# Attention block on one core: the order of TensorE's work inside a block of two key tiles

## What was changed

In a block, TensorE issued the maxima and the scores, then the side product, then (blocks 2 and 3) the group norm's small product, then (blocks 1 and 5) the key totals, then the values. After the change it issues the maxima and the scores, the key totals, the values, the side product, and the group norm's small product last. The instructions, their waits and the order of the other engines are unchanged.

```diff
@@ -525,6 +525,16 @@
                     scores(t, par, u + 1)
                     if measured:
                         max_tile(n + 1, of_max[0], of_max[1], of_max[2] + 1)
+                    if b == 1 and before:
+                        key_totals(t - 1, 1, n + 2)
+                    if b == 5:
+                        key_totals(t, 0, n + 2 if measured else t.at(2 * LT, 2 * LT))
+                    if b > 0:
+                        values(t, par, u - 2)
+                        values(t, par, u - 1)
+                    elif before:
+                        values(t - 1, 1 - par, 2 * LT - 2)
+                        values(t - 1, 1 - par, 2 * LT - 1)
                     if side_groups(t)[b]:
                         target, group = side_groups(t)[b]
                         if group in (K1, K0):
@@ -539,16 +549,6 @@
                             group_product(t + AHEAD)
                         else:
                             group_spread(t + AHEAD)
-                    if b == 1 and before:
-                        key_totals(t - 1, 1, n + 2)
-                    if b == 5:
-                        key_totals(t, 0, n + 2 if measured else t.at(2 * LT, 2 * LT))
-                    if b > 0:
-                        values(t, par, u - 2)
-                        values(t, par, u - 1)
-                    elif before:
-                        values(t - 1, 1 - par, 2 * LT - 2)
-                        values(t - 1, 1 - par, 2 * LT - 1)
```

## What the kernel has to compute

```python
# x (16, 512, 32, 32), NUM_GROUPS 32, nh 8, hd 64, L 1024
h = group_norm(x, norm_w, norm_b)
qkv = jnp.einsum('oc,bcl->bol', qkv_w, h.reshape(B, C, L)) + qkv_b[None, :, None]
qkv = jnp.transpose(qkv.reshape(B, 3, nh, hd, L), (1, 0, 2, 4, 3))
q, k, v = (qkv[0], qkv[1], qkv[2])
attn = jax.nn.softmax(jnp.einsum('bnqd,bnkd->bnqk', q, k) * hd ** (-0.5), axis=-1)
h = jnp.einsum('bnqk,bnkd->bnqd', attn, v)
h = jnp.transpose(h, (0, 1, 3, 2)).reshape(B, C, L)
h = jnp.einsum('oc,bcl->bol', proj_w, h) + proj_b[None, :, None]
return h.reshape(B, C, H, W) + x
```

## The kernel as it stood

| | before |
|---|---|
| time, median of 3 (lowest, highest) | 3860.03 us (3859.37, 3860.68) |
| profiled execution, its own time | 3859.13 us |
| its span | 3857.3 us |
| granted clock of TensorE, mean | 0.996 |
| busy: PE | 3694.1 us (96%) |
| busy: POOL | 2601.8 us (67%) |
| busy: DVE | 1979.4 us (51%) |
| busy: ACT | 1792.2 us (46%) |
| share of the chain that ended last: PE, DVE, ACT | 82%, 7%, 5% |

### Its profile

The page is one execution under the profiler, slowest core; times in us unless marked ns, Lnnn a source line. Parts: engine busy times, 40 slices in busy tenths (PEclk is TensorE's granted clock), DMA queues, the critical chain, the costliest instruction groups (busy, mean ns, idle before and its releaser), DMA issues.

```text
span 3857.3 us, 69851 instructions
## 1 busy us (share of the span) xinstructions
PE 3694.1 (96%) x25900; PEld 1580.7 (41%) x25900; DVE 1979.4 (51%) x2380; ACT 1792.2 (46%) x2129; POOL 2601.8 (67%) x1279
## 2 busy tenths in 40 slices
PE   2899999999999999999999999999999999999997
PEld 1344344344344344344444444444444444444442
DVE  7554555555554555555555555555555555555442
ACT  1354444444444444444444444444444444444443
POOL 1477766766766767766766667667766767766664
PEclk9999999999999999999999999999999999999999
DMA  2001111111111111111111111111111111110102
GB/s 89 15 15 29 37 40 37 37 34 44 37 32 45 38 32 45 37 32 46 37 32 45 38 32 40 42 31 38 45 31 37 45 32 37 43 33 26 34 26 72
DMA packets 181603, 145.95 MB, mean 38 GB/s; under 512 B 121056, under 2 KB 121312, under 8 KB 181216
## 3 DMA queue, kind: packets, MB, share of 16 engines
q1 hardware_dynamic: 181216, 140.99, 12.4%
HBM read 106.05 MB, written 34.08 MB: 36 GB/s over the span
## 4 chain that ended last, share of the span: by engine, by line
PE 82%; DVE 7%; ACT 5%; issue 3%; POOL 2%; DMA 1%; SPq 0%; DVEq 0%; POOLq 0%; ACTq 0%
PE pv L477 18%; PE side L396 9%; PE side L398 8%; PE side L397 8%; PE maxes L443 7%; PE score L459 5%; PE score L465 5%; PE score L463 5%; PE score L461 5%; PE side L408 3%; PE side L410 3%; PE side L409 3%; DVE neg_max L825 2%; ACT q_hi L599 2%; DVE stats L699 2%
## 5 line engine op out<-in xcount | busy, mean ns | idle before, releaser
L929 POOL TENSOR_TENSOR key_sums_all<-key_sums_all,prob_all 128x1024 f32<-128x1024 f32 x768 | 1810.0, 2357 | 853.9 <-ACT prob_all L617 816.5
L825 DVE TENSOR_REDUCE neg_max<-maxes 128x2 f32<-128x1024 f32 x1018 | 1245.3, 1223 | 946.3 <-PE maxes L443 935.3
L617 ACT ACTIVATE prob_all<-score,exp_bias 128x1024 f32<-128x1024 f32 x1024 | 1085.8, 1111 | 1098.0 <-PE score L465 1097.4
L477 PE MATMUL pv<-prob_all,v 128*64 128x512 f32 x4096 | 986.9, 603 | 4.1 <-ACT o_raw L622 4.1
L926 POOL TENSOR_TENSOR key_sums_all<-prob_all 128x1024 f32<-128x1024 f32 x128 | 301.3, 2354 | 315.2 <-ACT prob_all L617 315.2
L443 PE MATMUL maxes<-k_hi,q_hi 64*128 64x512 f16 x2036 | 405.1, 394 | 59.3 <-DVE neg_max L825 27.4
L477 PEld LDWEIGHTS pv<-prob_all,v 128*64 128x64 f32 x4096 | 259.9, 136 | 463.4 <-issue 445.1
L459 PE MATMUL score<-q_hi,k_hi 64*128 64x512 f16 x2048 | 390.7, 377 | 0.0
L463 PE MATMUL score<-q_hi,k_lo 64*128 64x512 f16 x2048 | 390.6, 376 | 0.0
L465 PE MATMUL score<-m_rows,m_weights 64*128 64x512 f16 x2048 | 390.6, 376 | 0.0
L461 PE MATMUL score<-q_lo,k_hi 64*128 64x512 f16 x2048 | 390.6, 376 | 0.0
(11 more groups left out here) (113 smaller groups left out, 3894.3 us busy)
## 6 DMA issues: line engine op xcount, KB each, us to landing
denom<-inverse_sums SPq DMA_DIRECT2D x256, 128.0 KB, 3.1
x_res<-in_x SPq DMA_DIRECT2D x128, 256.0 KB, 3.2
out_y<-y_tile SPq DMA_DIRECT2D x128, 256.0 KB, 2.8
x_norm<-in_x SPq DMA_DIRECT2D x58, 512.0 KB, 3.5
m_rows<-neg_cols SPq DMA_DIRECT2D x256, 1.0 KB, 2.0
z_cols<-z_rows SPq DMA_DIRECT2D x256, 2.0 KB, 2.0
prob_all<-in_L_conv_qkv_w SPq DMA_DIRECT2D x3, 1024.0 KB, 12.1
o_hi<-in_x SPq DMA_DIRECT2D x4, 512.0 KB, 4.8
```

Source lines behind the costliest of these rows:

```text
L477: mm = pe.matmul(pv[D * h : D * h + D, :], v[par][:, kt, D * h : D * h + D], prob[u % SLOTS][:, h, :], start=(kt == 0), stop=(kt == LT - 1))
L617: act.activation(prob[u % SLOTS], score[u % 2][:], ACT.Exp, bias=exp_bias[:, 0:1], scale=SCALE).then_inc(s_exp, 1)
L825: dve.tensor_reduce(neg_max[qh][:, :, j, kh], bank[:], AX_X, ALU.max, negate=True).then_inc(s_maxed, 1)
L929: pool.tensor_tensor(acc, acc, prob[u % SLOTS], ALU.add).then_inc(s_pool, 1)
```

## Expected

TensorE, busy 96% of the span at full clock, was taken to bound the steps; waits of 2.8 + 2.8 + 2.7 + 1.9 + 0.5 + 1.4 = 12.1 us a step, about 750 us, gave 4600 us, range 4480 to 4690.

## Measured

The kernel now needs 18.9% more time.

The kernel took 4590.77 us in place of 3860.36 us: the ratio is 1.189, with a 95% interval of 1.188 to 1.191. It is 730 us slower, within the stated range.

What follows compares the result with a forecast made beforehand.

Steps and rivals of the forecast that it cites:

- That TensorE bounds the steps at full clock: Whole kernel: TensorE is busy 96% of the span at full clock, so all added waits lie on its path.
- The totals' wait for the reduction: Blocks 1 and 5: key totals right behind the second maxima wait for their reduction, 1.4 us, twice a step.
- The wait for ScalarE's copy of the totals: Block 2: first maxima wait for the copy, queued behind two side product activations, then VectorE holds the second maxima; 2.8 us lost.
- ahead of block 6: After block 5's totals: same chain, one activation less but the normalisation on VectorE; estimated 2.7 us a step.
- The wait of block 3's maxima for `g_mean`: Block 2's values no longer cover the chain from side product to `g_mean`, so block 3's maxima wait 1.9 us more.
- Block 3's small product: Block 3: the group norm's product has a short chain, an estimated wait of about 0.5 us a step.
- The reductions behind VectorE's reading of the side product: Blocks 1, 7 and 0: reductions stand behind VectorE's side bank reading, which ends closer to them; estimated 1.4 us a step together.
- The sum: All waits on TensorE's path together: 12.1 us a step, less in first and last steps, about 750 us over 64 steps.
- The other side that the prediction named: Readers of `maxes` catch up and values free ScalarE's output copy sooner: nothing lost, about 3850 us; faster 0.01, same 0.02.

## Review

### Why the prediction was right in its sum, and where two of its steps missed

**The main cause.** The change put the side product last in a block, right ahead of the next block's maxima. ScalarE and VectorE read the side product, and behind it in the same in-order queues stand the copy of the key totals, the copy of the group mean and the reductions that free the shared bank `maxes`. Values and totals, 2.8 us in block 1 and 1.9 in block 2, used to run on TensorE in that time. Shown: with TensorE's new order kept and only the two readers' queues rearranged, so that VectorE reads the side product after the next reduction and ScalarE copies the totals ahead of it, the time fell from 4590.8 to 4028.5 us, by 562 us, where the change had cost 730. Some 35 us of the 562 are a gain beyond the change, as waits of 0.30 and 0.50 us a step that the old order had fell to 0 and 0.25; the old kernel held 0.8 us a step of such waits, so the rearranged queues by themselves can explain no more than some 50 us. The main part of what is left is the other wait the change opened: the totals now come right behind the second maxima and wait 1.40 us for their reduction, twice a step, about 180 us over 64 steps. With the totals alone moved the kernel was 242 us slower, with the values alone 439.

**That TensorE bounds the steps at full clock: half right.** It does bound them, but the clock did not stay. In the changed kernel single stretches of a step run at half of it. Stretches of its trace around block 2 (columns: stretch, its length, PE busy, granted clock; a wait of 2.11 us ended at 2236.09, one of 2.36 us at 2247.20):

```profile
2225.00:2237.00 12.00, 7.86 (x46) 1.00 0.00 0
2237.40:2240.40 3.00, 3.00 (x14) 0.50 0.04 1
2240.80:2247.30 6.50, 4.14 (x22) 1.00 0.04 3
2247.60:2250.80 3.20, 3.20 (x18) 0.50 0.05 1
```

**The totals' wait for the reduction, forecast at 1.4 us twice a step: right.** The trace has 1.40 us, both times.

**The wait for ScalarE's copy of the totals, forecast at 2.8 us in block 2: right; ahead of block 6, forecast at 2.7 us: wrong, it was 1.4.** In block 2 TensorE waited 2.11 us for the copy and 0.85 for VectorE, where it had waited 0.30: 2.7 more. The prediction took the same for the next block after the other totals, because VectorE's normalisation stands there between the side product and the reduction, and had held it for 2.1 us. Kernel before, block 5: GpSimd's two additions to the sums over the keys and, begun under them, VectorE's normalisation:

```profile
2013.39 4.80 POOL L929 TENSOR_TENSOR key_sums_all<-key_sums_all,prob_all 128x1024 f32<-128x1024 f32 x2 [2.92 <-ACT prob_all L617]
...
2016.62 2.12 DVE L729 TENSOR_SCALAR x_norm<-x_norm,g_mean,rstd 128x1024 f32<-128x1024 f32 x1
```

Kernel after, the same block, with GpSimd idle from 2057.64 to 2061.44:

```profile
2056.48 1.16 POOL L939 TENSOR_TENSOR o_lo<-o_raw,o_hi 128x512 f16<-128x512 f32 x1
...
2058.77 0.41 PE L443 MATMUL maxes<-k_hi,q_hi 64*128 64x512 f16 x2 [1.27 <-ACT z_rows L627]
2058.93 0.80 DVE L729 TENSOR_SCALAR x_norm<-x_norm,g_mean,rstd 128x1024 f32<-128x1024 f32 x1
```

The normalisation took 0.80 us in place of 2.12, and that is the 1.3 us by which the term was too big, about 80 us over 64 steps. (The row's 1.27 us counts from the modelled end of the matmul before; from start to start the blocks grew by 1.4.) The later side product had moved it out from under GpSimd's additions. The Trainium skill, GPSIMD Engine Reference, "8. Key points", says that GpSimd shares its SBUF interfaces with VectorE and contends with its instructions in a 2-port mode or with two SBUF inputs. The two traces agree with it; that it is this interface was not isolated. The traces say more exactly what is lost: in the old kernel the normalisation ended 0.55 us after the end of GpSimd's addition that ran when it began, and so it did in every kernel where it was held (last section).

**The wait of block 3's maxima for `g_mean`, VectorE's copy of the group mean, forecast 1.9 us more: right.** It went from 0.50 to 2.36 us. **Block 3's small product, forecast 0.5: too big.** Its wait came to 0.3 us. **The reductions behind VectorE's reading of the side product, forecast 1.4: close,** as block 1 grew by 0.8 us for it and blocks 0 and 7 by about 0.2 each.

**The sum.** 2.8 + 2.7 + 1.4 + 1.9 + 0.3 + 1.2 = 10.3 us is what a step at full clock grew by, from 58.1 to 68.4 us. The mean step, with the clock and the loop's turns in it, grew by 12.2 us, from 58.2 to 70.4, which meets the forecast 12.1 by other terms. The forecast 12.1 us would have given 750 us; 10.3 us give some 640. What made the total right after all is what the prediction did not have. The clock that was not granted is 110 us (0.024 of 4586) in place of 15 (0.004 of 3857), up to 95 us, part of which falls into waits anyway. The five turns of the loop add about 16 us (last section). So a term some 80 us too big and a clock loss of up to 95 us that the sum did not have stood against each other, and the closeness of 4600 to 4590.8 is partly luck.

**The other side that the prediction named,** readers that catch up at no cost and a time of about 3850 us, did not occur: in the order of their queues each reads the side product first. How much that matters showed when one reader was moved. With ScalarE's copy of the totals alone put ahead of its reading of the side product nothing of the waits came back, as VectorE's queue held the same end, and the kernel took 4689.1 us, 98 more, which the lower granted clock (0.955 in place of 0.976) accounts for. With VectorE's copy of the group mean alone put ahead, 2.1 us of wait a step went and 1.0 came back at the next reduction: the kernel became 72 us faster, where 120 had been expected.

### What to carry to other kernels

When a long product is moved next to a shared bank's next use, list for each engine that reads that product what stands behind it in its queue; every bank freed there is late by the product's whole chain. Before a wait is priced as gone, ask which queue ends second: moving one copy ahead in ScalarE's queue cost 98 us, moving one in VectorE's gave 72, rearranging both queues 562. And price a duration from the trace together with what ran beside it, as a reordering also moves that away.

### What the runs showed of the hardware that was not expected

- **The clock fell after waits of two to three microseconds, and the grouping of the waits went with how often.** With nearly the same wait in block 2 of a step, once as 2.11 and 0.85 us with scores between, once as 3.02 us in one piece, the mean granted clock was 0.976 and 0.955, and the kernels 98 us apart. Where the longest wait inside a step was 1.40 us it stayed at 0.996. A granted clock of 0.50 showed as values of 3.68 us in place of 1.94. The two levels seen are 1.00 and 0.50, that is 2.4 and 1.2 GHz. The Trainium skill, TensorE: Matmul & The Clock Gate, "Part 1: The HAM clock gate", names a cold state at 1.2 GHz and a warm one at 2.4 GHz. The traces, all of one core, show these two levels and no other.
- **A VectorE normalisation of 128x1024 float32 took 0.80, 1.49, 2.11, 2.34 or 2.85 us,** its medians in the eight kernels (0.80 in four of them). It took 0.80 where GpSimd was idle, and also where GpSimd's operation ended 0.17 us after its start. In the four kernels where it took longer, it ended 0.55 us after the end of the GpSimd operation that ran when it began, whatever its own start. With the values alone moved, GpSimd's operation ended at 1864.19 us and the normalisation at 1864.73:

```profile
1863.03 1.16 POOL L939 TENSOR_TENSOR o_lo<-o_raw,o_hi 128x512 f16<-128x512 f32 x1
1863.24 1.49 DVE L729 TENSOR_SCALAR x_norm<-x_norm,g_mean,rstd 128x1024 f32<-128x1024 f32 x1
```

  It took 2.85 where GpSimd's pair of additions began 0.06 us before it, and that pair took longer as well, 5.11 in place of 4.78 us (timeline of the kernel with both queues rearranged):

```profile
2038.41 5.11 POOL L935 TENSOR_TENSOR key_sums_all<-key_sums_all,prob_all 128x1024 f32<-128x1024 f32 x2 [3.17 <-ACT prob_all L617]
2038.47 2.85 DVE L729 TENSOR_SCALAR x_norm<-x_norm,g_mean,rstd 128x1024 f32<-128x1024 f32 x1
```

- **At each of the five turns of the loop VectorE stood idle for 2.7 to 3.6 us in the kernel after, and 1.8 to 2.6 in the kernel before,** with nothing in the profile that it waits for. In the old order TensorE's waits there stayed at 0.4 us or less, as the values ran meanwhile; with the side product last it waits as long as VectorE, about 3 us. Timeline of the kernel before, then of the kernel after, each at one of the turns:

```profile
813.77 1.23 DVE L825 TENSOR_REDUCE neg_max<-maxes 128x2 f32<-128x1024 f32 x1 [2.60 <-issue]
```

```profile
1505.03 0.75 DVE L819 SCALAR_TENSOR_TENSOR y_tile<-side,row_scale,x_res 128x512 f32<-128x512 f32 x1 [3.33 <-PE side L398]
...
1509.38 1.23 DVE L825 TENSOR_REDUCE neg_max<-maxes 128x2 f32<-128x1024 f32 x1 [3.61 <-issue]
1510.67 0.62 PE L443 MATMUL maxes<-k_hi,q_hi 64*128 64x512 f16 x2 [3.62 <-DVE neg_max L825]
```

What VectorE does in that time stays open; no run was made on it.
